# One graph-attention and expert layer: strip s of the rows changes from rows 128s+p to rows 64p+s

## The edit

A strip s held rows 128s to 128s+127, row 128s+p in partition p. After the change it holds rows 64p+s, so partition p owns the 64 rows 64p to 64p+63 over all strips. A group of eight strips loads x in 8 KB pieces per partition where it had eight of 1 KB, and a table write of four strips has pieces of 4160 B where it had four of 1040 B. The adjacency rows of a strip are still read in pieces of 16 KB, but the rows of neighbouring partitions lie 2 MB apart where they lay 32 KB apart. The number of the row that each slot carries follows (`token_no`), as do three loads of the dense path, which runs only when a row has too many neighbours.

```diff
+        x_strips = x.rearrange("(p s) d -> p s d", p=P)
+        adj_strips = adj.rearrange("(p s) c -> p s c", p=P)
+        adj_columns = adj.rearrange("(p s) (c b) -> p s c b", p=P, b=NS)
+        table_strips = table[0:N, :].rearrange("(p s) d -> p s d", p=P)
...
-                sp.dma_start(x_sb[:, bass.ds(g * GROUP, GROUP), :],
-                             x[bass.ds(g * GROUP * P, GROUP * P), :].rearrange("(r p) d -> p r d", p=P)
+                sp.dma_start(x_sb[:, bass.ds(g * GROUP, GROUP), :], x_strips[:, bass.ds(g * GROUP, GROUP), :]
                              ).then_inc(xg_in[par], 16)
...
-                sp.dma_start(raw_all[:, b * 2 * C:(b + 1) * 2 * C], adj[bass.ds(t * P, P), h * 2 * C:(h + 1) * 2 * C]).then_inc(raw_in[b], 16)
+                sp.dma_start(raw_all[:, b * 2 * C:(b + 1) * 2 * C], adj_strips[:, bass.ds(t, 1), h * 2 * C:(h + 1) * 2 * C].rearrange("p o c -> p (o c)")).then_inc(raw_in[b], 16)
...
-            pool.iota(token_no[:, :], [[P, NS]], base=0, channel_multiplier=1,
+            pool.iota(token_no[:, :], [[1, NS]], base=0, channel_multiplier=NS,
                       allow_small_or_imprecise_dtypes=True).then_inc(consts, 1)
...
-                pool.dma_start(table[bass.ds((g * GROUP + r) * P, CHUNK * P), :].rearrange("(r p) d -> p r d", p=P),
+                pool.dma_start(table_strips[:, bass.ds(g * GROUP + r, CHUNK), :],
                                table_rows_sb[par][:, r:r + CHUNK, :]).then_inc(tab_out[par], 16)
```

More of the change, by code:

```diff
@@ L478, in dense @@
                         sp.nop(nofuse=True)
-                        sp.dma_start(adj_block[:, :], adj[bass.ds(t * P, P), bass.ds(b * P, P)]).then_inc(d_in, 16)
+                        with nc.allow_non_contiguous_dma(reason="the general path takes every NS-th column"):
+                            sp.dma_start(adj_block[:, :], adj_columns[:, bass.ds(t, 1), :, bass.ds(b, 1)].rearrange("p o c i -> p (o c i)")
+                                         ).then_inc(d_in, 16)
                         sp.wait_ge(d_in, (t * NS + b) * 16 + 16)
@@ L485, in dense @@
                         sp.nop(nofuse=True)
-                        sp.dma_start(G[0][:, 0, :], table[bass.ds(b * P, P), :]).then_inc(d_wh, 16)
+                        sp.dma_start(G[0][:, 0, :], table_strips[:, bass.ds(b, 1), :].rearrange("p o d -> p (o d)")).then_inc(d_wh, 16)
                         sp.wait_ge(d_wh, (t * NS + b) * 16 + 16)
@@ L490, in dense @@
                     sp.nop(nofuse=True)
-                    sp.dma_start(xr[par], x[bass.ds(t * P, P), :]).then_inc(xr_in[par], 16)
+                    sp.dma_start(xr[par], x_strips[:, bass.ds(t, 1), :].rearrange("p o d -> p (o d)")).then_inc(xr_in[par], 16)
                 dense_strips(sp, dense)
```

## The program it belongs to

```python
def reference(x, adj, W, a, router_w, router_b, W1, b1, W2, b2):   # x (8192, 256), adj (8192, 8192) int32
    Wh = layernorm(x) @ W
    e = (Wh @ a1)[:, None] + (Wh @ a2)[None, :]
    e = where(e > 0, e, 0.2 * e)
    e = where(adj > 0, e, -9e15)                    # about 4 neighbours in a row
    x = x + elu(softmax(e, axis=1) @ Wh)
    xf = layernorm(x)
    idx = argmax(xf @ router_w.T + router_b)        # one of 32 experts for each row
    h = relu(xf @ W1[idx] + b1[idx])
    return x + relu(h @ W2[idx] + b2[idx])
```

## Baseline

| | before |
|---|---|
| time, median of 3 runs (us) | 1069.75 (1063.73 to 1072.62) |
| the profiled execution: time, span (us) | 1071.22, 1069.5 |
| mean granted TensorE clock | 0.909 |
| busy, share of the span: TensorE, ScalarE, VectorE, GpSimd | 84%, 74%, 71%, 64% |
| moved by DMA | 357.32 MB, mean 334 GB/s |
| packets, all; under 2 KB | 84778; 52655 |
| queue of SyncE: packets, MB, share of 16 engines | 56226, 296.78, 72.7% |
| queue of GpSimd: packets, MB, share of 16 engines | 27776, 60.06, 16.1% |
| last chain of work, largest parts | gathers from the table 23%, issuing them on GpSimd 13% |

### Profiler output for the unedited kernel

One profiled execution on the slowest core, in us unless ns is written; L12 is line 12 of the kernel. 1 busy time (PEld: TensorE's weight loads), 2 busy tenths in 40 slices (PEclk: granted clock), 3 DMA queues, 4 the chain that ended last, 5 costly groups with the idle time before them and its releaser, 6 DMA issues.

```text
span 1069.5 us, 25562 instructions
## 1 busy us (share of the span) xinstructions
PE 895.4 (84%) x4523; PEld 614.3 (57%) x4524; DVE 758.4 (71%) x4010; ACT 787.4 (74%) x1339; POOL 682.0 (64%) x766
## 2 busy tenths in 40 slices
PE   5989388989898898888888988999889957289994
PEld 3767155656555565555565555665556646267773
DVE  5888267877787787777887787877778874445663
ACT  2666578889798898888898988889889811166663
POOL 3777356666676676665776776667667675156664
PEclk9999689999898998898998998989898986599998
DMA  9997979999999999999999999999999996155551
GB/s 350 391 389 268 374 268 412 372 413 378 411 396 393 405 388 388 367 389 403 389 409 402 393 414 393 410 370 405 395 414 387 304 239 135 37 157 168 170 168 47
DMA packets 84778, 357.32 MB, mean 334 GB/s; under 512 B 26070, under 2 KB 52655, under 8 KB 68353
## 3 DMA queue, kind: packets, MB, share of 16 engines
q1 hardware_dynamic: 56226, 296.78, 72.7%
q0 software_dynamic: 27776, 60.06, 16.1%
q10 hardware_dynamic: 736, 0.05, 0.0%
HBM read 343.67 MB, written 32.05 MB: 351 GB/s over the span
## 4 chain that ended last, share of the span: by engine, by line
PE 32%; DMA 26%; issue 19%; POOL 16%; DVE 6%; POOLq 1%; DVEq 0%; ACT 0%; ACTq 0%
DMA G_all<-wh_table,idx 23%; POOL G_all L614 13%; PE psO L1661 7%; PE psW L1577 6%; PE psO L1798 4%; PE psF L1595 2%; PE psO L1586 2%; PE psL L1787 1%; PE psW L1787 1%; DMA wh_table<-mean_sb 1%; PE psO L1663 1%; PE psO L1568 1%; PE psT L1671 1%; POOL out_x L690 1%; PE psW L1779 1%
## 5 line engine op out<-in xcount | busy, mean ns | idle before, releaser
L614 POOL DMA_INDIRECT G_all<-wh_table,idx x384 | 410.0, 1068 | 234.7 <-issue 128.6
L737 ACT ACTIVATE sg<-raw_all,minus_tiny 128x1024 fp8e4<-128x1024 int32 x256 | 311.3, 1216 | 2.9 <-DMA raw_all<-in_adj 2.7
L740 ACT ACTIVATE sg<-raw_all,minus_half 128x1024 fp8e4<-128x1024 int32 x256 | 313.0, 1223 | 0.0
L1586 PE MATMUL psO<-word_no,share 128*128 128x512 bf16 x885 | 211.3, 380 | 0.0
L1661 PE MATMUL psO<-G_all,diag 128*128 128x256 f32 x640 | 194.2, 462 | 15.5 <-DVE diag L1161 15.5
L1661 PEld LDWEIGHTS psO<-G_all,diag 128*128 128x128 f32 x640 | 144.0, 234 | 42.6 <-issue 18.4
L1586 PEld LDWEIGHTS psO<-word_no,share 128*128 128x128 bf16 x885 | 87.7, 104 | 90.9 <-issue 1.1
L1595 PE MATMUL psF<-sg,fold_w 128*128 128x512 bf16 x512 | 136.6, 390 | 0.0
L900 DVE MAX8 top_word<-psF 128x8 f32<-128x256 f32 x256 | 108.2, 425 | 12.8 <-issue 10.6
L690 POOL DMA_INDIRECT out_x<-raw_all,tok x81 | 78.9, 974 | 59.6 <-DVE raw_all L1517 31.5
L644 POOL DMA_INDIRECT regions<-x,posu x64 | 67.7, 1058 | 42.9 <-issue 23.8
(11 more groups left out here) (224 smaller groups left out, 1856.5 us busy)
## 6 DMA issues: line engine op xcount, KB each, us to landing
raw_all<-in_adj SPq DMA_DIRECT2D x128, 2048.0 KB
raw_all<-regions SPq DMA_DIRECT2D x84, 130.0 KB, 2.1
wh_table<-G_all POOLq DMA_DIRECT2D x16, 520.0 KB, 9.5
x_sb<-in_x SPq DMA_DIRECT2D x8, 1024.0 KB, 16.8
G_all<-wh_table,idx POOLq DMA_INDIRECT x384
regions<-pad_row SPq DMA_DIRECT2D x32, 130.0 KB
x_sb<-in_L_ffn_W SPq DMA_DIRECT2D x4, 512.0 KB
x_sb<-in_L_ffn_W SPq DMA_DIRECT2D x8, 256.0 KB
```

What stands on the lines that cost most here:

```text
L614: pool.indirect_dma_start(out=G[par][:, k, :], out_offset=None, in_=table[:, :], in_offset=bass.IndirectOffsetOnAxis(ap=idx[par][:, k:k + ...
L737: act.activation(sign_of[par][q][0], raw_of[b][q % 2][0], ACT.Identity, bias=minus_tiny[:, 0:1], scale=TINY, saturate=False)
L740: act.activation(sign_of[par][q][1], raw_of[b][q % 2][1], ACT.Sign, bias=minus_half[:, 0:1], saturate=False).then_inc(a_sg, 1)
L1586: pe.matmul(psO[par][:, :], share[:, :], word_no[:, 0:2, :].rearrange("p q w -> p (q w)"), start=True, stop=True)
```

## On the chip

The kernel now needs 5.5% more time.

| | before | changed |
|---|---|---|
| time, median of 10 runs (us) | 1072.94 (1063.73 to 1076.96) | 1131.47 (1123.74 to 1145.27) |
| ratio of the times, 95% interval | | 1.055 (1.0509 to 1.0591) |
| the profiled execution: span (us) | 1069.5 | 1130.9 |
| mean granted TensorE clock | 0.909 | 0.886 |
| packets, all; under 2 KB | 84778; 52655 | 77610; 44463 |

A forecast was written before the change was run, and what follows sets the result against it. The prediction took TensorE to bound the first stage and gather latency the second. Gains of 1 and 2 us in the first, 0 us in the second and third, made 1069.75 - 3 = 1067 us, range 1050 to 1095 us.

The forecast's parts named there:

- The term for the adjacency loads: Second stage: adjacency loads keep bytes and pieces, only the distance of rows is new; same rate expected, 0 us.
- The rounds hang on the latency of the gathers: Second stage: gathers held VectorE 108.4 us, adjacency data held ScalarE only 2.7 us, so gather latency sets the round.
- The strongest way to the other side: Second stage: rows 2 MB apart read slower, 5% more per strip, 32 us, making 1099 us; slower by over 1%: 0.33.
- The 1 us to be gained by an earlier first group of x: Start of the first stage: first group of x lands earlier, before the statistics that begin at 11.11 us; 1 us gained.
- The 2 us to be gained at the wait for the mean row: End of the first stage: the 10.54 us wait for the table after the mean row shortens by 2 us.
- TensorE sets the pace of the first stage: First stage: TensorE, busy 25.64 of 27.00 us, paces the groups, so shorter transfers only make slack there.

## Looking back

### Why the prediction was wrong

The forecast was 1067 us, from 1050 to 1095 us: nothing for the new distance of the adjacency rows, and 3 us gained by the longer pieces of x and of the table.

**The main cause.** The adjacency rows of a strip now lie exactly 2 MB apart, and at that distance the same 16 KB pieces are read more slowly. With the adjacency rows alone changed the kernel took 1132.59 us beside 1068.49 us, ratio 1.0594. With everything changed but the adjacency rows it took 1074.48 us, ratio 1.0072. With adjacency rows 63 instead of 64 rows of 32 KB apart, nearly as far spread but off the 2 MB, it took 1064.09 us, ratio 0.9996. Loads by themselves ran at 360 to 366 GB/s with rows 2 MB apart and at 413 to 415 GB/s with rows 32 KB apart.

The Trainium skill, DMA: Bandwidth & Descriptors, "Latency and other measured facts", has this effect under "HBM row pitch at large powers of two", for copies of 16 KB pieces from HBM to HBM: less rate at a pitch of 2 MiB, and full rate again when a few KiB are added to a larger such pitch. The runs here agree in kind: 2 MB is slow, and 2 MB less 32 KB is not. The size differs: that section gives 164 GB/s against 214, some 23% less, and loads into the core lost 11 to 13% of their rate here. The section offers a cause, streams in step that meet on the same channels, as an inference; no run here tests it.

**The term for the adjacency loads, "I expect the same rate from it, 0 us".** This step failed, and with it the sum. The prediction took the rate of a transfer to be a matter of its bytes and pieces, and those did not change. The distance of the rows did: with the adjacency rows alone changed, SyncE's packets took 52 us more of the 16 engines' time and the kernel some 64 us more. The trace of before had shown little room to hide this, a DMA share of 0.99 over 506 us.

**The rounds hang on the latency of the gathers.** The waits fit this step, but do not prove it. The step said that each round waits for the gathered rows of the table and not for adjacency data. ScalarE waited only 6.2 us for adjacency rows even in the changed kernel, while VectorE's wait for the gathers rose from 108.4 to 138.9 us. The rounds grew by 52.7 us between the profiled executions, while this wait grew by 30.5 us over the whole execution. In the last chain the gathers rose from about 246 to 339 us, but their issue on GpSimd fell from about 139 to 68 us, so the chain's parts are not costs by themselves. A part of the loss also shows at TensorE: its wait for VectorE's `slot_s` rose from 63.9 to 91.1 us, the mean granted clock from 294 to 800 us went from 0.93 to 0.90 (more of the time at 1.2 instead of 2.4 GHz), and the weighted sums took 491 ns where they took 462. With the rows 63 apart the mean clock of the execution was 0.914, beside 0.909 before, and the loss was gone, so the clock followed the slow reads here and did not begin the loss. A rival stays open: the DMA engines were full in the rounds before and after (0.99 and 0.98), so their rate may set the pace, with the gathers' wait as the place where it shows. No run changed the gathers alone.

**The strongest way to the other side.** The prediction's rival named the right mechanism, slower reads of rows 2 MB apart, but took 5% and 32 us for it, where the kernel lost 58.5 us (some 64 us with that part alone). The 5% came from no row of the profile, and the range ended at 1095 us, below even the 1099 us that the rival itself gave. Nor does the rate alone give the size: by themselves the loads with rows 2 MB apart took (93.20 - 80.84) / 16 = 0.77 and (91.64 - 81.22) / 16 = 0.65 us longer each, and 128 of them would make 83 to 99 us. In the kernel SyncE's packets took 52 us more, 0.41 us for each load. Why a load loses less among gathers than by itself was not tried.

**The 1 us to be gained by an earlier first group of x.** The sign was wrong: the first statistics began 7.3 us later, at 18.43 instead of 11.11 us, and with the adjacency rows put back still at 17.92 us. Those statistics were not held by x. The instructions ahead of them on VectorE waited for TensorE's first transposes, and these until 14.84 instead of 7.52 us for a load of 1 KB, the attention vector, on ScalarE's queue. The new loads of x, in the other queue, held that load up.

**The 2 us to be gained at the wait for the mean row, which is written to the table last.** In the changed kernel the wait was 10.78 us beside 10.54, no gain. With the adjacency rows put back it was 6.27 us, a gain of 4.3 us; with the adjacency rows alone changed it was 13.19 us. So the longer pieces gained here, and the slow adjacency packets took the gain back.

**TensorE sets the pace of the first stage.** The step said that shorter transfers would only make slack there. In the changed kernel this held. Windows from 27 to 107 us before, in the changed kernel, with the adjacency rows put back, and with the adjacency rows alone changed (window and length; busy us of TensorE, its weight loads, VectorE, ScalarE and GpSimd; clock, DMA share, GB/s):

```profile
27.00:107.00 80.00, 73.72 (x384) 57.32 (x383) 67.65 (x246) 52.57 (x93) 63.44 (x78) 1.00 0.94 349
```

```profile
27.00:107.00 80.00, 73.16 (x371) 56.91 (x371) 63.88 (x231) 51.83 (x88) 56.67 (x73) 0.98 0.88 325
```

```profile
27.00:107.00 80.00, 73.92 (x375) 57.76 (x376) 66.14 (x243) 52.70 (x88) 58.29 (x74) 0.99 0.86 333
```

```profile
27.00:107.00 80.00, 70.22 (x346) 54.40 (x345) 63.03 (x236) 47.42 (x79) 58.11 (x72) 0.95 1.00 340
```

In the changed kernel TensorE was as busy as before (73.2 beside 73.7 us) while the DMA share fell from 0.94 to 0.88, and from the first statistics to the mean row it took 104.2 us, beside 101.7 us before and 102.2 us with the adjacency rows put back. Only with short pieces of x and slow adjacency reads together did the transfers slow the stage: the DMA share was 1.00, TensorE was busy 70.2 us, and the same stretch took 109.4 us. There the first statistics were on time (10.60 us) and the mean row left 7.2 us late. That delay and the 7.3 us that the long pieces cost with the adjacency rows put back do not add up: together they made 9.9 us.

### What to carry to other kernels

When a layout changes how far apart the rows of one transfer lie, that distance is a change of its own, even where bytes and pieces stay: look whether the DMA share is near 1 where it acts, and time the loads by themselves at the old, the new and a slightly shifted distance before the kernel is built on it. Here one row less in 64 kept the wide spread and lost nothing, though as a probe that reads some rows twice; a padded layout was not built. And longer pieces in one queue are not always free for small loads in another: what the first instructions wait for should be looked up by name in the chain.

### What the runs showed of the hardware

The median time from issue to landing of the first loads, before and changed (the third column has the changed kernel with the adjacency rows put back):

| load (queue) | before | changed | rows put back |
|---|---|---|---|
| weights of the attention, 256 KB (SyncE, first) | 3.3 | 3.1 | 3.2 |
| attention vector, 2 loads of 1 KB (ScalarE) | 5.1 | 8.4 | 8.3 |
| router weights, 32 KB (ScalarE) | 7.5 | 14.0 | 13.2 |
| router bias, 16 KB (ScalarE) | 10.7 | 19.2 | 17.7 |

The pieces of x went from 1 KB to 8 KB, and by the medians the small loads of the other queue landed 1.6 to 1.9 times as late. Of the two attention loads only the second was late: the first landed in 3.5 us beside 4.1, the second in 13.4 us beside 6.1. SyncE issues the same loads in the same order in both kernels, but not at the same times. Its second adjacency load, before and changed (start, duration):

```profile
3.15 4.77 SPq L428 DMA_DIRECT2D raw_all<-in_adj  x1
```

```profile
3.02 0.33 SPq L431 DMA_DIRECT2D raw_all<-in_adj  x1
```

So SyncE had its first five loads issued at 3.35 us where it took until 7.92 us, and more bytes stood in its queue early on. Two things changed for the small loads, then, longer pieces and an earlier queue of bytes, and no run parts them. The Trainium skill, DMA: Bandwidth & Descriptors, "Queues, rings and completion order", says that each DMA engine takes turns between the queues that have work, a packet at a time. The rows agree in kind: beside longer pieces the small loads wait longer. How long one turn was in these kernels no run shows.

The table's pieces of 4160 B did not show as fewer packets. GpSimd's queue has 27776 packets in both kernels, and the 7168 packets that went are those of x (8192 of 1 KB became 1024 of 8 KB). A table write landed in 9.3 us beside 9.5 (the median).
